# A tenth embedding table looked up from SBUF, lookups placed behind the gram, and the third layer in strips

### What does this kernel compute?

```
e = stack([tbl_f[ids[:, f]] for f in range(27)], axis=1)     # (2048, 27, 128)
interactions = einsum('bfd,bgd->bfg', e, e)                  # 27 x 27 dot products per sample
x = interactions.reshape(B, 27 * 27)[:, TRIL_IDX]            # the 351 pairs below the diagonal
h = concatenate([bottom, x, bottom], axis=1)                 # (2048, 607)
h = maximum(h @ W_top1 + b_top1, 0)                          # 607 -> 512
h = maximum(h @ W_top2 + b_top2, 0)                          # 512 -> 256
y = h @ W_top3                                               # 256 -> 1
```

### What was edited?

One more table of 1250 rows (k = 7) is kept in SBUF: ten tables are looked up, 17 gathered. `OWN` says which tables are looked up in which half of four, so that now two halves of four have a pair and a single. The ring of masks has 5 entries in place of 8. On TensorE and ScalarE all lookups of a half come behind its gram, with two blocks of the first layer, or the second layer, between the transposes and the gram. The third layer's one output row is made in four strips of columns, each by weights padded to 32 columns, so that the result stands in rows 0, 32, 64 and 96 of the bank.

```diff
-HOT_TABLES = SMALLEST[:2] + NEXT[:1] + SMALLEST[2:]
+HOT_TABLES = SMALLEST[:4] + NEXT[:1] + SMALLEST[4:6] + NEXT[1:2] + SMALLEST[6:]
-OWN = [[(0, 1), (2,)], [(3, 4)], [(5, 6)], [(7, 8)]]
+OWN = [[(0, 1)], [(2, 3), (4,)], [(5, 6), (7,)], [(8, 9)]]
-MASKS = 8
+MASKS = 5
+Y_COLUMNS = 32
+Y_STRIPS = 128 // Y_COLUMNS
 FRONT_ORDER = [("lookup", 0), ("lookup", 1), ("lookup", 2), ("transpose", 0, 0), ("transpose", 0, 1), ("lookup", 3),
-               ("transpose", 0, 2), ("transpose", 0, 3), ("transpose", 0, 4), ("lookup", 4)]
+               ("transpose", 0, 2), ("lookup", 4), ("transpose", 0, 3), ("transpose", 0, 4), ("lookup", 5)]
...
 # ScalarE
             for h in range(1, HALVES):
                 for g in range(NG):
                     copy_transposed(h, g)
...
+                if h % 2 == 0 and h >= 4:
+                    copy_y(h // 2 - 2)
-                if h < LAST:
-                    copy_lookup(AFTER[h][0])
                 copy_pairs(h)
+                if h % 2 == 0:
+                    relu1(h // 2 - 1, 0)
+                elif h >= 3:
+                    relu2(h // 2 - 1)
                 if h < LAST:
                     place_early(h + 1)
-                    for n in AFTER[h][1:]:
+                    for n in AFTER[h]:
                         copy_lookup(n)
                     place_late(h + 1)
...
+                if h % 2 == 0:
+                    relu1(h // 2 - 1, 1)
...
 # VectorE
+            def masks_behind_gram(h):
+
+                n = AFTER[h][0]
+                pair_used = entries_to(n + 1) + MASKS
+                make_entries(entries_to(n) + MASKS, pair_used)
+                copy_lookup(n)
+                for single in AFTER[h][1:]:
+                    make_entries(pair_used, entries_to(single + 1) + MASKS)
+                    copy_lookup(single)
...
             for h in range(1, HALVES):
                 for g in range(NG):
                     copy_transposed(h, g)
...
+                copy_pairs(h)
+                if h < LAST:
+                    masks_behind_gram(h)
...
 # TensorE
             def layer3(u):
                 _, at, size = unit_columns(u)
                 pe.wait_ge(h2_made, u + 1)
+                part = size // Y_STRIPS
                 for c in range(N2 // 128):
-                    last = nc.tensor.matmul(layer3_out(u), w3[:, c:c + 1], h2[:, c, at:at + size],
-                                            start=(c == 0), stop=(c == N2 // 128 - 1))
+                    for t in range(Y_STRIPS):
+                        last = nc.tensor.matmul(layer3_out(u)[t * Y_COLUMNS:(t + 1) * Y_COLUMNS, :], w3[:, c, :],
+                                                h2[:, c, at + t * part:at + (t + 1) * part],
+                                                start=(c == 0), stop=(c == N2 // 128 - 1))
...
             for h in range(1, LAST):
-                transpose(h, 0)
-                transpose(h, 1)
-                if h % 2 == 0 and h >= 4:
-                    layer3(h // 2 - 2)
-                if h % 2 == 1 and h >= 3:
-                    layer1(h // 2 - 1, [3])
-                for g in range(2, NG):
+                for g in range(NG):
                     transpose(h, g)
-                look_up(AFTER[h][0])
+                if h % 2 == 0:
+                    if h >= 4:
+                        layer3(h // 2 - 2)
...
+                    layer1(h // 2 - 1, range(2))
+                elif h >= 3:
+                    layer2(h // 2 - 1)
                 multiply_pairs(h)
-                for n in AFTER[h][1:]:
+                for n in AFTER[h]:
                     look_up(n)
...
-                if h % 2 == 0 and h >= 2:
-                    layer1(h // 2 - 1, range(3))
-                if h % 2 == 1 and h >= 3:
-                    layer2(h // 2 - 1)
-            transpose(LAST, 0)
-            transpose(LAST, 1)
-            layer1(TILES - 2, [3])
-            transpose(LAST, 2)
-            transpose(LAST, 3)
+                if h % 2 == 0:
+                    layer1(h // 2 - 1, range(2, 4))
+            for g in range(NG):
+                transpose(LAST, g)
             layer2(TILES - 2)
-            transpose(LAST, 4)
             multiply_pairs(LAST)
```

More of the change, by code:

```diff
@@ L97 @@
 FRONT_ORDER = [("lookup", 0), ("lookup", 1), ("lookup", 2), ("transpose", 0, 0), ("transpose", 0, 1), ("lookup", 3),
-               ("transpose", 0, 2), ("transpose", 0, 3), ("transpose", 0, 4), ("lookup", 4)]
-assert FRONT == 5 and NG == 5
+               ("transpose", 0, 2), ("lookup", 4), ("transpose", 0, 3), ("transpose", 0, 4), ("lookup", 5)]
+assert FRONT == 6 and NG == 5
 FILLS = []
@@ L163, in build @@
         w2 = sb("w2", [128, N1 // 128, N2], fp32)
-        w3 = sb("w3", [128, N2 // 128], fp32)
+        w3 = sb("w3", [128, N2 // 128, Y_COLUMNS], fp32)
         b1 = sb("b1", [128, N1 // 128], fp32)
@@ L169, in build @@
         h2 = sb("h2", [128, N2 // 128, TILE], fp32)
-        y = sb("y", [1, TILE], fp32)
+        y = sb("y", [128, TILE // Y_STRIPS], fp32)
         col_bank = [ps(f"col_bank{b}", [128, 512]) for b in range(BANKS)]
@@ L209, in stage_of @@
         def stage_of(k):
-            at = k % STAGES * 8 * D
+            at = (0, 8 * D, 18 * D)[k % STAGES]
             return pairs[:, at:at + CHUNKS[k] * D]
@@ L264, in layer3_out @@
         def layer3_out(u):
+            _, _, size = unit_columns(u)
             if u == TILES:
-                return gram_bank[0][0:1, :, :].rearrange("p q g -> p (q g)")[:, 0:HALF]
-            _, _, size = unit_columns(u)
-            return mlp_bank[1][0:1, 0, 0:size]
+                return gram_bank[0].rearrange("p q g -> p (q g)")[:, 0:size // Y_STRIPS]
+            return mlp_bank[1][:, 0, 0:size // Y_STRIPS]
         block = ctx.enter_context(nc.Block())
@@ L330, in store_y @@
                 sp.wait_ge(y_made, UNITS if t == TILES - 1 else t + 1)
-                sp.dma_start(out_d[:, t * TILE:(t + 1) * TILE], y[:, :]).then_inc(y_stored, 16)
+                parts_of_y = 2 if t == TILES - 1 else 1
+                out = out_d[:, t * TILE:(t + 1) * TILE].rearrange("a (h c s) -> c (a h) s", h=parts_of_y, c=Y_STRIPS)
+                src = y[0:128:Y_COLUMNS, :].rearrange("c (h s) -> c h s", h=parts_of_y)
+                sp.dma_start(out, src).then_inc(y_stored, 16)
             sp.dma_start(idx[:, :, :].rearrange("p h f -> p (h f)"), idx_d).then_inc(idx_loaded, 16)
@@ L343, in _ @@
                 load_table(k)
-                if k % 2 == 0:
-                    load_hot_ids(k // 2)
+                if k in (4, 6, 8, 9):
+                    load_hot_ids((k + 1) // 2)
             load_hot_ids(FRONT)
@@ L351, in _ @@
             sp.dma_start(w2[:, :, :], w2_d.rearrange("(c p) n -> p c n", p=128)).then_inc(weights_loaded, 16)
-            sp.dma_start(w3[:, :], w3_d).then_inc(weights_loaded, 16)
+            sp.dma_start(w3[:, :, :].rearrange("p c m -> p (c m)"), w3_d).then_inc(weights_loaded, 16)
             sp.dma_start(b1[:, :], b1_d).then_inc(weights_loaded, 16)
@@ L452, in copy_y @@
                     act.wait_ge(y_stored, 16 * min(u, TILES - 1))
-                nc.scalar.activation(y[0:1, at:at + size], layer3_out(u), ACT.Copy).then_inc(y_made, 1)
+                nc.scalar.activation(y[:, at // Y_STRIPS:(at + size) // Y_STRIPS], layer3_out(u), ACT.Copy).then_inc(y_made, 1)
             for k in (0, 1, 2):
@@ L460, in _ @@
             copy_lookup(1)
-            for k in (5, 6):
-                make_high(k)
+            make_high(5)
             copy_lookup(2)
@@ L465, in _ @@
             copy_transposed(0, 1)
-            for k in (7, 8):
+            for k in (6, 7):
                 make_high(k)
             copy_lookup(3)
[L469 to L478, removed]
+            copy_transposed(0, 2)
+            make_high(8)
+            copy_lookup(4)
+            make_high(9)
+            copy_transposed(0, 3)
+            copy_transposed(0, 4)
+            for m in range(WINDOW):
+                for n in [n for n in range(FRONT) if LOOKUPS[n][0] in OWN[m]]:
+                    if n == FRONT - 1:
+                        copy_lookup(n)
+                    for k in LOOKUPS[n][0]:
+                        fill = lookup_fill(n, k)
+                        act.wait_ge(col_copied[fill % BANKS], fill // BANKS + 1)
+                last = place_hot(0, m)
             last.then_inc(hot_copied, 1)
@@ L489, in _ @@
                     copy_transposed(h, g)
[L490 to L498, removed]
-                if h < LAST:
-                    copy_lookup(AFTER[h][0])
+                if h % 2 == 0 and h >= 4:
+                    copy_y(h // 2 - 2)
                 copy_pairs(h)
+                if h % 2 == 0:
+                    relu1(h // 2 - 1, 0)
+                elif h >= 3:
+                    relu2(h // 2 - 1)
                 if h < LAST:
                     place_early(h + 1)
-                    for n in AFTER[h][1:]:
+                    for n in AFTER[h]:
                         copy_lookup(n)
```

(66 more changed lines are left out.)

### Where does the old version spend its time?

The page is one execution under the profiler, slowest core; times in us unless marked ns, Lnnn a source line. Parts: engine busy times, 40 slices in busy tenths (PEclk is TensorE's granted clock), DMA queues, the critical chain, the costliest instruction groups (busy, mean ns, idle before and its releaser), DMA issues.

```text
span 424.7 us, 8767 instructions
## 1 busy us (share of the span) xinstructions
PE 359.8 (85%) x3512; PEld 307.9 (72%) x3512; DVE 217.0 (51%) x396; ACT 150.9 (36%) x333; POOL 306.2 (72%) x295
## 2 busy tenths in 40 slices
PE   0898795985998889988697999949997799959987
PEld 0887684865886678867585788828885798759776
DVE  2889787827173673727173673616362463403120
ACT  3344332232435232524215143521535052604333
POOL 5777777678777777777777777777777777777310
PEclk9999998989899989999989899988999599966999
DMA  8987743132323423141412423141222322222100
GB/s 209 227 226 216 172 119 98 46 95 74 104 59 77 135 63 100 50 132 45 120 45 81 129 64 100 49 132 44 72 85 76 104 63 77 66 71 57 45 20 2
DMA packets 20450, 39.81 MB, mean 94 GB/s; under 512 B 7167, under 2 KB 11475, under 8 KB 20410
## 3 DMA queue, kind: packets, MB, share of 16 engines
q0 software_dynamic: 9312, 18.94, 16.9%
q1 hardware_dynamic: 11036, 20.25, 16.4%
q10 hardware_dynamic: 62, 0.06, 0.1%
HBM read 36.14 MB, written 0.01 MB: 85 GB/s over the span
## 4 chain that ended last, share of the span: by engine, by line
PE 38%; POOL 20%; DVE 13%; issue 11%; DMA 6%; SPq 5%; DVEq 4%; ACT 2%; ACTq 1%; POOLq 0%
POOL rows L288 20%; PE col_bank L654 19%; DVE mask L551 8%; PE gram_bank L685 6%; PE mlp_bank L708 5%; SPq L326 5%; DVEq L558 3%; DMA hot_i<-in_hot_ids 3%; DVE pairs L586 3%; DMA rows<-in_tbl,idx 2%; PE mlp_bank L704 2%; PE col_bank L668 2%; DMA pairs<-in_tbl 1%; PE mlp_bank L740 1%; DVE mask L555 1%
## 5 line engine op out<-in xcount | busy, mean ns | idle before, releaser
L288 POOL DMA_INDIRECT rows<-in_tbl,idx x288 | 304.4, 1057 | 92.7 <-issue 83.8
L654 PE MATMUL col_bank<-mask,parts 125*128 125x512 f32 (+3 forms) x708 | 167.3, 402 | 15.1 <-DVE mask L551 13.7
L654 PEld LDWEIGHTS col_bank<-mask,parts 125*128 125x128 f32 x708 | 139.0, 222 | 37.9 <-DVE parts L592 11.9
L551 DVE TENSOR_SCALAR mask<-hot_i,rowid 125x1024 fp32r<-125x1024 int32 (+3 forms) x152 | 104.1, 685 | 42.4 <-PE col_bank L654 19.2
L576 DVE COPY eT<-col_bank 128x512 f32<-128x512 f32 (+1 forms) x38 | 24.4, 651 | 105.3 <-PE col_bank L668 98.5
L685 PE MATMUL gram_bank<-eT 128*58 128x52 f32 x2048 | 61.9, 222 | 12.8 <-DVE pairs L586 9.4
L685 PEld LDWEIGHTS gram_bank<-eT 128*58 128x58 f32 x2048 | 59.4, 138 | 18.3 <-DVE pairs L586 9.8
L668 PE MATMUL col_bank<-ident,rows 128*128 128x128 f32 x288 | 42.7, 286 | 32.8 <-DMA rows<-in_tbl,idx 26.2
L668 PEld LDWEIGHTS col_bank<-ident,rows 128*128 128x128 f32 x288 | 33.5, 145 | 42.2 <-DMA rows<-in_tbl,idx 29.9
L385 ACT ACTIVATE eH<-col_bank 128x512 f32<-128x512 f32 (+3 forms) x26 | 12.9, 507 | 139.5 <-PE col_bank L654 139.4
L428 ACT ACTIVATE pairs<-gram_bank 26x208 f32<-26x208 f32 x128 | 44.2, 345 | 34.5 <-PE gram_bank L685 27.8
(11 more groups left out here) (31 smaller groups left out, 70.7 us busy)
## 6 DMA issues: line engine op xcount, KB each, us to landing
hot_i<-in_hot_ids SPq DMA_DIRECT2D x13, 512.0 KB, 4.0
rows<-in_tbl,idx POOLq DMA_INDIRECT x288
pairs<-in_tbl SPq DMA_DIRECT2D x8, 448.0 KB
hot_i<-in_hot_ids SPq DMA_DIRECT2D x5, 256.0 KB, 4.3
bottom<-in_bottom SPq DMA_DIRECT2D x8, 128.0 KB, 4.0
hot_i<-in_hot_ids SPq DMA_DIRECT2D x2, 384.0 KB, 6.2
x<-pairs SPq DMA_DIRECT2D x16, 39.0 KB
pairs<-in_tbl SPq DMA_DIRECT2D x1, 560.0 KB
```

The costliest lines, as they stand in the source:

```text
L288: pool.indirect_dma_start(out=rows_of(h, g)[:, i * D:(i + 1) * D], out_offset=None, in_=tables[GATHERED_TABLES[f]], in_offset=bass.Indirec ...
L551: last = nc.vector.tensor_scalar(mask[0:ROWS, entry % MASKS, 0:2 * size], ids, row_of(ks[0], c), None, ALU.is_equal)
L654: last = nc.tensor.matmul(col_bank[fill % BANKS][:, 0:size], parts[k][0:ROWS, part, c * D:(c + 1) * D], mask[0:ROWS, entry % MASKS, at:at ...
```

### How long did it take before?

| what | value |
|---|---|
| median of 3 runs | 426.8 us (426.75 to 427.44) |
| the profiled execution, its own time | 426.81 us |
| its span in the profile | 424.7 us |
| TensorE busy | 359.8 us (85%) |
| GpSimd busy | 306.2 us (72%) |
| VectorE busy | 217.0 us (51%) |
| ScalarE busy | 150.9 us (36%) |
| mean granted TensorE clock | 0.94 |

### What did the forecast say?

GpSimd's gather issue and TensorE were taken to run nearly level. Terms -15 + 7 + 4 - 1 = -5 us, plus a further gain of 1 to 2 us from filled waits, gave 420.5 us, range 411 to 431.

### Did it help?

Faster: a run takes 2.0% less time than it did.

| | before | changed |
|---|---|---|
| median time | 426.82 us (424.5 to 428.61, 10 runs) | 418.38 us (415.93 to 420.54, 10 runs) |
| ratio, 95% interval | | 0.9796 (0.9764 to 0.9828) |
| span of the profiled execution | 424.7 us | 419.4 us |
| first gram begins (profiled) | 48.4 us | 63.5 us |
| last gram begins | 403.8 us | 398.0 us |

The change took 8.4 us off the median. The profiled execution of the changed kernel took 421.27 us, so its trace shows only 5.3 us of that. Of the four executions of the changed kernel with 14 gathers left out, reported further down, the one at 415.19 us counts as slow: the ratio leaves it out, the median of 411.98 us does not, and without it that median is 411.6 us.

A forecast was written before the change was run, and what follows sets the result against it.

The forecast's parts named there:

- filling TensorE's waits for rows: On TensorE, lookups placed behind the gram fill its waits for rows, with masks made ahead: 1 to 2 us gained.
- GpSimd's load: Gather issue on GpSimd over the kernel: 272 gathers and mask slowing take 373 us instead of 388, 15 us less.
- the charge: On GpSimd, gathers slowed by 23 us of added VectorE masks, ten per lookup in five lookups: some 5 us.
- The front: Before the first gram: one added lookup's table load, split and masks make that gram about 6 us later.
- GpSimd's wait: At the first gram: GpSimd arrives earlier with two gathers fewer and only waits longer, charged 7 us.
- The end: In the 50 us behind half 14's last gather, TensorE full at clock 0.70: one added lookup costs 4 us.
- TensorE's room: Between front and end: three other lookups (15 us) fit in TensorE's 22 us idle from 200 to 374, and as much before.
- The feared slowdown: Five mask entries and late x blocks cost TensorE 1 to 2 us in each of 15 halves: near 434 us; slower 0.24.
- The third layer in strips: Third layer's output made in strips: gives back 1 us.

### Why was the prediction right?

The forecast was 420.5 us, and 418.4 us were measured. The mechanism, fewer gathers on the engine that issues them without a pause, was right. That the number came so close is partly luck: the gather load fell by 3.6 us more than forecast and the end cost less, while the front cost GpSimd 4.9 us more, and these errors cancelled.

**Main cause: GpSimd had to issue 16 gathers fewer.** Before the change GpSimd issued 288 gathers almost without a pause, and that set the middle of the kernel. With 14 gathers left out and nothing else changed, the old kernel fell from 426.9 to 408.9 us, 1.3 us for each. The new order of the work without the tenth table gave nothing: 426.7 us, ratio 0.9994 (0.9968 to 1.002). The forecast had credited it with 1 to 2 us for filling TensorE's waits for rows; with nine tables these waits grew instead, from 26.2 to 36.2 us. So the 8.4 us come from the gathers, less what the table that replaces them costs.

**GpSimd's load, forecast -15 us: right in kind, measured -18.6.** Busy time and issue gaps fell from 388.2 to 369.6 us. The forecast charged 5 us because the ten further masks in each lookup would slow the gathers beside them. In fact the mean of a gather went from 1057 only to 1062 ns: what 272 gathers take above 1.25 us each is 29.6 us (369.6 - 340), against 28.2 us before, so the charge was 1.4 us and not 5. Part of that is due to the late front: while GpSimd stood 16.5 us at the first gram, VectorE made 13 masks that no gather ran beside. In the changed kernel with one condition taken away, that the gathers of half 2 wait for the first gram, the gathers were busy 3.7 us longer (292.5 against 288.8 us). The Trainium skill, page "GPSIMD Engine Reference", section "Specifications", says that GpSimd shares its SBUF interfaces with VectorE and contends with VectorE instructions that run in a 2-port performance mode or have two inputs in SBUF. The traces agree that some VectorE work slows a gather: 0.94 us undisturbed, up to 1.60 us beside 1024-wide masks, and up to 1.99 us where the subtraction that makes a table's low part, which has two inputs in SBUF, runs beside it, as here in the kernel before:

```profile
10.26 1.23 DVE L592 TENSOR_TENSOR parts<-pairs,parts 125x1024 fp32r<-125x1024 f32 x1 [2.32 <-ACT parts L376]
...
10.30 1.99 POOL L288 DMA_INDIRECT rows<-in_tbl,idx  x1 [0.30 <-issue]
```

No run here shows whether the mask instructions run in such a mode. This timeline of the changed kernel has both widths of masks:

```profile
202.71 4.96 DVE L556 TENSOR_SCALAR mask<-hot_i,rowid 125x512 fp32r<-125x512 int32 x10 [0.23 <-PE col_bank L652]
...
204.99 0.98 POOL L290 DMA_INDIRECT rows<-in_tbl,idx  x1 [0.30 <-issue]
...
206.27 1.15 POOL L290 DMA_INDIRECT rows<-in_tbl,idx  x1 [0.31 <-issue]
...
208.44 4.14 DVE L552 TENSOR_SCALAR mask<-hot_i,rowid 125x1024 fp32r<-125x1024 int32 x5
...
210.46 1.40 POOL L290 DMA_INDIRECT rows<-in_tbl,idx  x1 [0.30 <-issue]
```

Beside the 512-wide masks, which are the ones the tenth table adds, a gather took 0.98 to 1.15 us here; wholly beside the 1024-wide ones 1.40.

**The front, forecast 6 us later: the step that was most mis-sized, it is 15.1 us** (first gram at 63.5 instead of 48.4 us). The forecast counted the new table's work on VectorE, which the trace has at 5.9 us, and no new waits. But with another order of tables, VectorE also waits 6.6 us longer, nearly all for ScalarE, which in its fixed order rounds a table only after it has copied a lookup. The last lookup of the front also took 1.6 us longer, at a granted clock of 0.81 instead of 1.00. Moving two roundings ahead of those copies brought the first gram 6.5 us earlier, to 57.0 us, and the median from 418.4 to 414.7 us. GpSimd's wait, forecast as 7 us, rose by 11.9 us (8.9 to 20.8), with one wait of 16.5 us at the first gram.

The forecast also had the wrong engine carry that loss. When half 2's gathers were let go without that wait, the time fell only to 416.1 us (ratio 0.9729, 0.9688 to 0.9769, which still touches the changed kernel's 0.9764 to 0.9828): GpSimd then waited 11.2 us at later grams. So the late front seems to cost mainly because TensorE begins its remaining 15 halves late and has little idle time left to catch up.

**The end, forecast +4 us for one more lookup: not there.** From the landing of half 14's last gather to the end there are 47.8 us (371.6 to 419.4) against 48.1 before (376.6 to 424.7), with 20 more lookup matmuls in it. The chain of work that ended last, in the changed kernel in that stretch (start, duration, what):

```profile
378.91 3.55 PE gram_bank L683 x128
382.46 6.18 PE col_bank L652 x52
```

The 52 matmuls of two lookups took 6.18 us and the gram 3.55. Before, with TensorE's granted clock at 0.70 from 374 to 397 us, 32 such matmuls took 6.72 us and the gram 5.81 us. From 370 to 392 us the changed kernel was granted 0.84, which paid for the added lookup. This compares one profiled execution of each. In the traces of the six other kernels that were run the gram of half 14 took about 3.6 us too, so a gram as slow as 5.81 us there stands in the trace of the kernel before alone; that every execution of that kernel has it is not shown.

**TensorE's room, forecast as enough for the other lookups: right, and now used up.** TensorE's waits for rows fell from 26.2 to 7.4 us, and 21 us (355.4 to 334.5) went from between the first and the last gram although it has four lookups more there. With 14 gathers left out of the changed kernel the time fell only 6.4 us (8.0 by the ratios), to 412.0, with no wait for rows left: GpSimd and TensorE now stand almost level.

**The feared slowdown did not come.** Neither the five masks nor the x blocks, wanted one lookup after the gram, held TensorE up. Between the grams its matmuls never wait for a mask or for x; VectorE waits for a free mask entry 13.2 us in 52 pieces of at most 0.5 us, against 22.5 us before with eight entries. The longest waits there are these:

```profile
PE col_bank L666 <- DVE eH L569: 12.4, 8, 1.9
PE col_bank L666 <- DMA rows<-in_tbl,idx: 7.4, 5, 2.4
PE col_bank L666 <- ACT eT L398: 6.3, 12, 0.9
```

12.4 us are for copies of the lookups, which VectorE makes only after the masks ahead.

**The third layer in strips** was given 1 us. The last one of the kernel takes 0.38 us on TensorE instead of 0.61, and its copy 0.20 instead of 0.27 us: 0.3 us at the end. It had no run of its own.

**Added up**, in the profiled executions: -18.6 us of gather load + 11.9 us of new waits on GpSimd, + 1.3 us from its last gather to the end (28.5 against 27.2), is -5.4 us, as the spans show within 0.1 us (424.7 to 419.4). The same terms were forecast at -15, +7 and +3 us. The medians differ by 8.4 us; the profiled execution of the changed kernel was 2.9 us above its median. Over its executions on record the time goes with TensorE's mean granted clock: those at 0.967 or more took 415.9 to 419.0 us, those at 0.963 or less 418.2 to 421.3 us, among them the profiled one at 0.962. Which is cause and which effect is open. Two more things stay open: whether the old order could have carried the tenth table, and what the ring of five masks costs by itself; neither was tried.

### What carries over to other kernels?

Look for the engine that issues without a pause: here its load set the time, and an order that removed TensorE's other waits gave nothing because those turned into waits for rows. When work is moved from it to another engine, count the front separately, in the fixed program order of every engine that takes part; a helper that prepares an operand only after another copy can cost as much as the new work itself. After such a move measure again by leaving out a little more of the old load: 14 gathers were worth 18 us before and 6 to 8 us after, which says that the next table moved this way will pay little.

### What did the runs show of the hardware that was not expected?

A gather's cost on GpSimd depends on the width of the mask that VectorE makes beside it. In the whole trace of the changed kernel, 68 gathers ran with VectorE idle and took 0.94 us in the median; 23 ran wholly beside 512-wide masks and took 0.94 to 1.15 us, median 1.06; 17 ran wholly beside 1024-wide masks and took 0.94 to 1.52 us, median 1.35. VectorE made 19 us more of masks (124.5 to 143.8), all in the narrow ones, and the gathers lost only 1.4 us more in total, though GpSimd stood still beside 13 masks of the front.

TensorE's granted clock was higher where it waited less. From first to last gram the mean was 0.91 with the new order alone, 0.93 before, 0.97 in the changed kernel and 0.98 with 14 gathers left out of that. Over the whole span and all executions on record the first two lie below the last two: 0.924 to 0.936 and 0.928 to 0.948 against 0.959 to 0.974 and 0.963 to 0.975. Here are the first and the third of these:

```profile
48.60:405.00 356.40, 306.58 (x3184) 258.83 (x3186) 178.64 (x333) 127.08 (x280) 269.89 (x258) 0.91 0.29 81
```
```profile
63.50:398.00 334.50, 307.52 (x3249) 262.20 (x3251) 191.83 (x372) 128.88 (x283) 250.72 (x238) 0.97 0.30 83
```

From the new order with nine tables to the changed kernel TensorE's busy time there rose by only 0.9 us (306.58 to 307.52) although it had four lookups more, and against the kernel before it fell by 2.0 us (from 309.48): an added load that fills waits for rows seems to be paid in part by the clock. That more waiting lowered the clock was not tried apart from the rest.
